# Layer 0's attentions: three PSUM banks in turn for coarse scores, one for results

**Profile.** One profiled execution on the slowest core, in us unless ns is written; L12 is line 12 of the kernel. 1 busy time (PEld: TensorE's weight loads), 2 busy tenths in 40 slices (PEclk: granted clock), 3 DMA queues, 4 the chain that ended last, 5 costly groups with the idle time before them and its releaser, 6 DMA issues. The chain is left out here.

```text
span 1633.6 us, 31279 instructions
## 1 busy us (share of the span) xinstructions
PE 1381.9 (85%) x12955; PEld 738.3 (45%) x12955; DVE 706.1 (43%) x1743; ACT 668.3 (41%) x933; POOL 359.5 (22%) x425
## 2 busy tenths in 40 slices
PE   5897997787999479278889898899678989898998
PEld 2554543453655368143453353335433543443345
DVE  6537661645663611153742662200546623743102
ACT  1343453143445222044565664222334656563222
POOL 5309300705700072300460003000000640003000
PEclk9898998798999679689999999999889999899999
DMA  2000001000000721200000003000000000011000
GB/s 74 2 2 2 2 2 47 1 2 1 3 2 2 266 56 48 55 1 0 2 2 0 1 2 117 0 0 0 22 0 0 3 1 1 1 70 48 0 0 14
DMA packets 14610, 34.89 MB, mean 21 GB/s; under 512 B 2785, under 2 KB 9666, under 8 KB 13906
## 3 DMA queue, kind: packets, MB, share of 16 engines
q1 hardware_dynamic: 11010, 27.44, 4.7%
q0 software_dynamic: 3456, 5.37, 1.2%
HBM read 27.44 MB, written 5.36 MB: 20 GB/s over the span
## 5 line engine op out<-in xcount | busy, mean ns | idle before, releaser
L828 ACT ACTIVATE prob<-ps 128x1024 f32<-128x1024 f32 (+1 forms) x320 | 282.9, 936 | 315.8 <-PE ps L799 254.5
L734 DVE TENSOR_REDUCE negrows<-ps 128x2 f32<-128x512 f32 x384 | 244.9, 686 | 88.1 <-PE ps L960 50.7
L842 POOL TENSOR_TENSOR kept<-prob,const 128x256 f32<-128x256 f32 x128 | 89.2, 729 | 402.5 <-ACT prob L828 364.0
L881 PE MATMUL ps<-prob,const 128*32 128x256 f32 (+1 forms) x2560 | 162.2, 366 | 0.0
L881 PE MATMUL ps<-prob,v 128*32 128x256 f32 (+1 forms) x1792 | 114.0, 349 | 1.0 <-ACT prob L828 1.0
L670 POOL TENSOR_SCALAR rounded_qk<-ya,early 128x256 bf16<-128x256 f32 x64 | 61.1, 959 | 242.3 <-ACT ya L503 126.5
L881 PEld LDWEIGHTS ps<-prob,const 128*32 128x32 f32 x2560 | 77.7, 111 | 49.9 <-issue 15.5
L1782 PE MATMUL ps<-xn,early 128*128 128x512 f32 x192 | 92.9, 613 | 5.1 <-ACT q L1878 5.1
L715 PE MATMUL ps<-rounded_qk 32*128 32x256 bf16 (+1 forms) x768 | 73.2, 276 | 20.5 <-DVE negrows L728 12.0
L388 ACT ACTIVATE sq<-ps 128x512 f32<-128x512 f32 x48 | 28.7, 597 | 140.2 <-PE ps L359 140.1
L734 DVE TENSOR_REDUCE maxes<-ps 128x3 f32<-128x384 f32 x128 | 64.1, 551 | 36.9 <-PE ps L715 36.9
(11 more groups left out here) (315 smaller groups left out, 2352.5 us busy)
## 6 DMA issues: line engine op xcount, KB each, us to landing
early<-in_feed SPq DMA_DIRECT2D x2, 3072.0 KB, 10.8
early<-in_moe SPq DMA_DIRECT2D x8, 512.0 KB, 10.5
late<-in_late SPq DMA_DIRECT2D x1, 3885.0 KB, 21.4
xw<-in_xT SPq DMA_DIRECT2D x3, 512.0 KB, 3.8
v<-x_kept SPq DMA_DIRECT2D x3, 512.0 KB, 7.9
early<-in_early SPq DMA_DIRECT2D x1, 1248.0 KB, 6.7
results<-xn SPq DMA_DIRECT2D x4, 270.0 KB
results<-xw SPq DMA_DIRECT2D x4, 270.0 KB
```

The source lines that it names most:

```text
L734: op = dve.tensor_reduce(to, src, AX.X, ALU.max, negate=True)
L828: act.activation(K.prob[:, slot(n, i), :, 0:w], K.ra_pair(part.name, "t", b, h)[:, :, 0:w], ACT.Exp, scale=scale).then_inc(*K.ra.free((par ...
L842: pool.tensor_tensor(K.kept[:, i, a, :, :], src, K.C("upper").unsqueeze(1).broadcast_to((P, 2, P)), ALU.mult).then_inc(*K.m.done("kept", p ...
L881: mm = pe.matmul(bank[32 * j:32 * j + 32, at + q0:at + q1], ones if at else value, moving, start=(first and step == 0), stop=(last and ste ...
```

**Starting point.**

| what | value |
|---|---|
| median of 3 runs | 1633.55 us (1628.02 to 1634.42) |
| the profiled execution, time / span | 1635.22 us / 1633.6 us |
| TensorE busy, share of span | 1381.9 us, 85% |
| VectorE / ScalarE / GpSimd busy | 706.1 / 668.3 / 359.5 us |
| 35 to 90 us (A, first pass): TensorE / VectorE / ScalarE busy | 46.09 / 34.60 / 18.23 us, granted clock 0.81 |
| 122 to 190 us (mostly B): the same | 57.46 / 49.28 / 24.68 us, granted clock 0.92 |
| 190 to 250 us (mostly C): the same | 57.20 / 36.90 / 31.21 us, granted clock 1.00 |

**Computes.**

```python
# A: self-attention, pages of 32 tokens
scores = jnp.einsum('bqhd,bkhd->bhqk', q, k) * scale
scores = jnp.where(allowed[None, None], scores, jnp.finfo(scores.dtype).min)
out = jnp.einsum('bhqk,bkhd->bqhd', jax.nn.softmax(scores, axis=-1), v).reshape(B, T, E)
return out @ wo
# B: causal, and C: cross
att = jnp.where(causal[None, None], jnp.einsum('bhqd,bhkd->bhqk', q, k) * scale, -jnp.inf)
y = jnp.einsum('bhqk,bhkd->bhqd', jax.nn.softmax(att, axis=-1), v)
attc = jnp.einsum('bhqd,bhkd->bhqk', qc, kc) * scale
y = y + jnp.einsum('bhqk,bhkd->bhqd', jax.nn.softmax(attc, axis=-1), vc)
return y.transpose(0, 2, 1, 3).reshape(x.shape[0], T, C) @ Wp + bp
```

**Patch.** The class `Ring` keeps a bank for each claim, counted from the last `restart`. Two rings are added over the same banks 0 to 3 that `rv` and `ro` use: `rs` (banks 0 to 2) for the coarse scores of turns 5 and later and for the turned maxima after the first, and `rw` (bank 3) for the results. At turn 0 TensorE waits until `rv` and `ro` are all freed. VectorE divides a turn's result one turn earlier, between the third and the fourth maximum. For A and C, TensorE sends the first pair of scores ahead of the values part of the weighing, as B did already. The projection of B and C takes C first.

```diff
+    def all_freed(self):
+        return self.marks.sem(self.name + "_freed"), len(self.claimed)
...
+        self.rs = Ring(marks, "rs", banks[0:3])
+        self.rw = Ring(marks, "rw", banks[3:4])
...
-def coarse(K, at, g, j):
-    return K.ro if GROUPS * at + g < AHEAD and j >= 2 else K.rv
+THREE = ('A', 'B', 'C')
+def coarse(K, name, at, g, j):
+    if GROUPS * at + g < AHEAD:
+        return K.ro if j >= 2 else K.rv
+    return K.rs if name in THREE else K.rv
+def maxima_ring(K, name, at):
+    return K.rs if at and name in THREE else K.rv
+def results_ring(K, name):
+    return K.rw if name in THREE else K.ro
...
 # stream_pe
+    three = turns[0][0].name in THREE
+    if three:
+        K.rs.restart()
     for u, (part, at, b, g) in enumerate(turns):
         exact(part, at, b, g)
         if g == GROUPS - 1 and u + 1 < len(turns):
             coming, cat, cb, _ = turns[u + 1]
             turn_pe(K, pe, coming.name, coming.kind, cat, cb)
-        if u and part.kind != "causal":
+        if u and part.kind != "causal" and not three:
             weigh_pe(K, pe, turns, u - 1, wide, values, 0)
+        if u == 0 and three:
+            pe.wait_ge(*K.rv.all_freed())
         if u + AHEAD < len(turns):
             scores(*turns[u + AHEAD], PAIRS[0])
-        if u and part.kind == "causal":
+        if u == 0 and three:
+            pe.wait_ge(*K.ro.all_freed())
+        if u and (part.kind == "causal" or three):
             weigh_pe(K, pe, turns, u - 1, wide, values, 0)
...
+    if three:
+        pe.wait_ge(*K.rs.all_freed())
+        K.ro.restart()
...
 # stream_dve
-            if j == 1 and u >= 2:
+            if three and j == 2 and u:
+                finish(u - 1)
+            if not three and j == 1 and u >= 2:
                 finish(u - 2)
-    finish(len(turns) - 2)
+    if not three:
+        finish(len(turns) - 2)
     finish(len(turns) - 1)
...
 # layer0_pe
-    gather_pe(K, pe, "wp_cross", [K.W0("wp"), K.W0("wp")], lambda i, s: K.parts["BC"[i]].out[:, half(s)],
-              lambda i, s: divided(K, "BC"[i], s))
+    gather_pe(K, pe, "wp_cross", [K.W0("wp"), K.W0("wp")], lambda i, s: K.parts["CB"[i]].out[:, half(s)],
+              lambda i, s: divided(K, "CB"[i], s))
```

More of the change, by code:

```diff
@@ L90, in __init__, with restart @@
         self.marks, self.name, self.banks, self.shared = marks, name, banks, shared
-        self.claimed, self.order = {}, []
-        self.freed_count = 0
+        self.begin()
     def begin(self):
-        self.claimed, self.freed_count = {}, 0
+        self.claimed, self.banks_of, self.freed_count, self.first = {}, {}, 0, 0
+    def restart(self):
+        self.first = len(self.claimed)
     def claim(self, *key):
@@ L99, in claim @@
         self.claimed[key] = len(self.claimed)
+        self.banks_of[key] = (self.claimed[key] - self.first) % len(self.banks)
         return self.bank(*key)
     def bank(self, *key):
-        n = len(self.banks)
-        return self.banks[self.claimed[key] % n]
+        return self.banks[self.banks_of[key]]
     def pair(self, key):
@@ L290, in __init__ @@
         self.ra = Ring(marks, "ra", banks[4:8])
+        self.rs = Ring(marks, "rs", banks[0:3])
+        self.rw = Ring(marks, "rw", banks[3:4])
     def begin(self, where):
         self.m.begin(where)
-        for r in (self.rv, self.ro, self.ra):
+        for r in (self.rv, self.ro, self.ra, self.rs, self.rw):
             r.begin()
@@ L666, in band_pool @@
         old, oat, ob, og = turns[n - len(TURNS)]
-        pool.wait_ge(*(coarse(K, oat, og, 3).full(old.name, "s", ob, 4 * og + 3) if form == "rough" else
+        pool.wait_ge(*(coarse(K, old.name, oat, og, 3).full(old.name, "s", ob, 4 * og + 3) if form == "rough" else
                        K.ra.full(old.name, "t", ob, 4 * og + 3)))
@@ L687, in rough_keys_dve @@
         dve.tensor_copy(part.rough[:, half(s)], part.key[:, half(s)]).then_inc(*K.m.done("rounded", part.name, s))
-def coarse(K, at, g, j):
-    return K.ro if GROUPS * at + g < AHEAD and j >= 2 else K.rv
+THREE = ('A', 'B', 'C')
[7 more added lines that the diff above has]
+    return K.rw if name in THREE else K.ro
 def narrow_scores_pe(K, pe, part, at, b, g, pair):
-    name, kind, ring = part.name, part.kind, coarse(K, at, g, pair[0])
+    name, kind, ring = part.name, part.kind, coarse(K, part.name, at, g, pair[0])
     banks = [ring.claim(name, "s", b, 4 * g + j) for j in pair]
@@ L721, in narrow_maxima_dve @@
 def narrow_maxima_dve(K, dve, part, at, b, g, j):
-    name, kind, h, ring = part.name, part.kind, 4 * g + j, coarse(K, at, g, j)
+    name, kind, h, ring = part.name, part.kind, 4 * g + j, coarse(K, part.name, at, g, j)
     bank, out = ring.bank(name, "s", b, h), K.negrows[:, at % 2, :, 32 * j + g]
@@ L743, in join_dve @@
     wide = K.negrows[:, at % 2].rearrange("p a (j x) -> p a j x", j=4)[:, :, :, 0:GROUPS]
-    dve.wait_ge(*coarse(K, at, GROUPS - 1, 3).freed(part.name, "s", b, HEADS - 1))
+    dve.wait_ge(*coarse(K, part.name, at, GROUPS - 1, 3).freed(part.name, "s", b, HEADS - 1))
     dve.tensor_copy(wide[:, 0], m[:, :, :, 0]).then_inc(*K.m.done("joined", part.name, b, 0))
@@ L749, in turn_pe @@
 def turn_pe(K, pe, name, kind, at, b):
-    bank = K.rv.claim(name, "m", b)
+    ring = maxima_ring(K, name, at)
+    bank = ring.claim(name, "m", b)
     if kind == "page":
@@ L754, in turn_pe @@
     else:
-        pe.wait_ge(*coarse(K, at, GROUPS - 1, 3).freed(name, "s", b, HEADS - 1))
-    if K.rv.reused(name, "m", b):
-        pe.wait_ge(*K.rv.room(name, "m", b))
+        pe.wait_ge(*coarse(K, name, at, GROUPS - 1, 3).freed(name, "s", b, HEADS - 1))
+    if ring.reused(name, "m", b):
+        pe.wait_ge(*ring.room(name, "m", b))
     for a in range(2):
         mm = pe.transpose(bank[:, tile(a)], K.negrows[:, at % 2, a, :], K.C("ident"))
-    mm.then_inc(*K.rv.fill(name, "m", b))
+    mm.then_inc(*ring.fill(name, "m", b))
 def turned_dve(K, dve, name, at, b, last):
-    dve.wait_ge(*K.rv.full(name, "m", b))
+    ring = maxima_ring(K, name, at)
+    dve.wait_ge(*ring.full(name, "m", b))
     if last:
         dve.wait_ge(*K.ra.full(last[0], "t", last[1], HEADS - 1))
-    dve.tensor_copy(K.shift[:, at % 2, :], K.rv.bank(name, "m", b)[:, 0:SEQ]).then_inc(*K.rv.free((name, "m", b)))
+    dve.tensor_copy(K.shift[:, at % 2, :], ring.bank(name, "m", b)[:, 0:SEQ]).then_inc(*ring.free((name, "m", b)))
 def narrow_exact_pe(K, pe, part, at, b, g):
@@ L775, in narrow_exact_pe @@
     if g == 0:
-        pe.wait_ge(*K.rv.freed(name, "m", b))
+        pe.wait_ge(*maxima_ring(K, name, at).freed(name, "m", b))
     pe.wait_ge(*K.m.since("banded_exact", name, b, g))
@@ L815, in used @@
     if wide or g == GROUPS - 1:
-        return K.ro.full(part.name, "o", (b, g) if wide else b)
+        return results_ring(K, part.name).full(part.name, "o", (b, g) if wide else b)
     return K.m.since("weighed", part.name, b, g)
@@ L851, in weigh_pe @@
     first, last = wide or g == 0, wide or g == GROUPS - 1
+    ring = results_ring(K, name)
     if stage == 0:
-        bank = K.ro.claim(*key) if first else K.ro.bank(*key)
+        bank = ring.claim(*key) if first else results_ring(K, part.name).bank(*key)
         if b == 0 and g == 0:
@@ L857, in weigh_pe @@
         pe.wait_ge(*K.ra.freed(name, "t", b, 4 * g + 3))
-        if first and K.ro.reused(*key):
-            pe.wait_ge(*K.ro.room(*key))
-    bank = K.ro.bank(*key)
+        if first and ring.reused(*key):
+            pe.wait_ge(*ring.room(*key))
+    bank = results_ring(K, part.name).bank(*key)
     ones = K.C("ones")[:, 0:32] if wide else K.C("own8")[:, 32 * g:32 * g + 32]
@@ L888, in weigh_pe @@
     if last:
-        mm.then_inc(*K.ro.fill(*key))
+        mm.then_inc(*ring.fill(*key))
     else:
@@ L896, in sums_act @@
     part, at, b, _ = turns[n]
-    bank, r = K.ro.bank(part.name, "o", b)[:, SEQ:], K.recip[:, at % 2, :]
-    act.wait_ge(*K.ro.full(part.name, "o", b))
+    bank, r = results_ring(K, part.name).bank(part.name, "o", b)[:, SEQ:], K.recip[:, at % 2, :]
+    act.wait_ge(*results_ring(K, part.name).full(part.name, "o", b))
     if at >= 2:
         old, _, ob, _ = turns[n - 2 * GROUPS]
-        act.wait_ge(*K.ro.freed(old.name, "o", ob))
+        act.wait_ge(*results_ring(K, old.name).freed(old.name, "o", ob))
     act.activation(r, bank, ACT.Ln).then_inc(*K.m.done("logs", part.name, b))
@@ L909, in divide_dve @@
     part, at, b, _ = turns[n]
-    dve.wait_ge(*K.ro.full(part.name, "o", b))
+    dve.wait_ge(*results_ring(K, part.name).full(part.name, "o", b))
     dve.wait_ge(*K.m.since("recip", part.name, b))
-    dve.tensor_tensor(part.out[:, seq(b)], K.ro.bank(part.name, "o", b)[:, 0:SEQ], K.recip[:, at % 2, :],
-                      ALU.mult).then_inc(*K.ro.free((part.name, "o", b)))
+    dve.tensor_tensor(part.out[:, seq(b)], results_ring(K, part.name).bank(part.name, "o", b)[:, 0:SEQ], K.recip[:, at % 2, :],
+                      ALU.mult).then_inc(*results_ring(K, part.name).free((part.name, "o", b)))
```

(26 more changed lines are left out.)

**Outcome.** Change in run time: -1.6%.

The kernel after takes 1607.09 us, the median of 4 runs (1605.18 to 1609.26), against 1633.99 us for the kernel before (4 runs, 1628.02 to 1635.86). The ratio is 0.9837, with a 95% interval of 0.9809 to 0.9865: 26.9 us faster. The prediction was 1621.5 us, with a range of 1611 to 1633, so the way was right and the size less than half.

The account below looks back on a forecast made before the run. The prediction took TensorE as nearly full, idling in the two-bank hand-over with VectorE. Gains of 4 and 5 us, less about 1 and 0.7, left about 7 a pass; two passes' 14 was taken as 12: 1621.5 us, between 1611 and 1633.

Parts of the forecast that it names:

- The first attention gives 4 us in each pass.: First attention of layer 0: half of TensorE's 8.0 us of waits for maxima would go, 4 us a pass.
- About 1 us in the cross turns.: Cross turns of layer 0's attentions: a gain of about 1 us, within 5 us for the other two attentions.
- Five waits of 0.26 us where causal turns run beside cross scores, and 3.0 us for the turned maxima.: Second and third attentions: with three banks, five 0.26 us waits and 3.0 us of waits for turned maxima would go.
- ScalarE's exponentials come close to setting the same period.: Layer 0's attentions: exponentials hold the exact scores' four banks and nearly set the period, so no more gain was counted.
- About 1 us for the waits at turn 0, and 0.7 us for a matmul that now follows the last division.: Costs set against the gain: two turn 0 waits, about 1 us; once, the projection's matmul after the last division, 0.7.
- VectorE, dividing early, might hold TensorE up at every batch end.: Strongest opposing case: 1.2 us at all 24 batch ends, 29 us, giving 1651 us; slower by over 0.5%: chance 0.08.

**Why the prediction was right in direction and half in size.**

**The main cause.** The third bank for coarse scores and the new order of TensorE's work gain together what neither gains alone. The new banks (with the early division and the projection's order) without the new order of scores took 14.9 us off, the new order with two banks cost 3.0 us, and both together took 26.9 us off: about 15 us come only from the two together. On top of the banks the order is worth 11.0 us. It saves TensorE two changes between tiles of 32 x 128 (scores) and 128 x 32 (weighing) in each turn, about 0.1 us each, and it puts the scores into the time in which the values would wait for the single result bank, 0.33 us at a batch end of the first attention. The price of a change is read from the starts of matmuls in the traces. The run that put two changes back, by sending the first pair of heads one by one, lost 30 us, but contains the lost sharing of the array too.

The prediction forecast 12 us, all from shorter waits for VectorE, and had no term for the order at all. That is the step that failed. It passed over the line of the change that sends the first pair of scores ahead of the values in the first and in the cross attention. The weight loads' idle time there is put down to "issue", as no other engine ends it, and so it stands in no row of waits for VectorE. That the 12 us lie near the banks' 14.9 is partly luck, as terms that were too large and too small offset each other.

**"The first attention gives 4 us in each pass."** The end of its first pass moved from 106.95 to 100.93 us, 6.0 us. The steady batch went from 15.01 to 13.12 us. The banks alone brought it to 14.18 and the end to 104.31 us. So of the 4 us forecast for the banks 2.6 came, and the larger rest of the 6.0 is the order: the plain turn fell from 3.47 to 3.21 us with the banks and to 3.00 with both.

**"About 1 us in the cross turns."** This term was the most mis-sized. Three batches with cross turns went from 16.34 + 16.39 + 16.33 to 14.37 + 14.80 + 14.80 us, 5.1 us a pass. With the banks alone they took 14.90 + 15.88 + 15.88 us, so 2.4 us are the banks' and 2.7 the order's: even the banks' share was over twice the term. The prediction took a TensorE that is busy almost without a break for one with nothing to give. But the busy time covered two needless changes of tiles per turn, and the turns still had room above what ScalarE allows. With scores in the midst of the values, the way from the exact scores to the row sums took 2.32 us; with scores behind the exact scores it took 2.08.

**"Five waits of 0.26 us where causal turns run beside cross scores, and 3.0 us for the turned maxima."** The mechanism was right. Where causal turns run beside cross scores the period fell from 3.70 to 3.50 us, 0.20 a turn. One of the five waits, the first, stayed in the kernel after. The mixed batch went from 15.83 to 14.48 us, and the full causal ones from 15.10 and 15.11 to 14.37. A kernel that kept everything but held the scores for the copy of the turned maxima again lost 0.59 us in every batch and 8.9 us in all. The prediction had counted this wait for the causal part alone. In the first and the cross attention the old order hid it behind the values, and the new order lays it open: with the new order on two banks TensorE waited 0.6 us for the copy after batch ends of both, where the kernel before had no such wait. The third bank closed it again.

**"ScalarE's exponentials come close to setting the same period."** Right as a mechanism, but as the reason to count no more it capped the sum too low: plain turns fell from 3.47 to 3.00 us in the first attention and from 3.86 to 3.59 in the cross one (3.73 with the banks alone). Plain causal turns are 3.50 us long in both kernels, so the causal part gained at its batch ends only. Cross turns stopped at 3.59 us, which is also the period of the last cross turns of the kernel before, where no scores are left to send. ScalarE's timeline of the kernel after, in the cross attention, shows it:

```profile
207.26 1.94 ACT L852 ACTIVATE prob<-ps 128x1024 f32<-128x1024 f32 x2 [0.59 <-PE ps L823]
...
210.85 1.94 ACT L852 ACTIVATE prob<-ps 128x1024 f32<-128x1024 f32 x2 [1.65 <-PE ps L823]
...
214.44 1.94 ACT L852 ACTIVATE prob<-ps 128x1024 f32<-128x1024 f32 x2 [1.65 <-PE ps L823]
```

The exact scores need all four of their banks, so a turn is 1.94 us of exponentials and 1.65 us until the next scores are there.

**"About 1 us for the waits at turn 0, and 0.7 us for a matmul that now follows the last division."** Neither came. The causal batch that holds turn 0 took 14.85 us before and 14.78 after, both at a granted clock of 0.87. The second pair of scores at turn 0 waited 1.38 us for VectorE before and 0.84 after. That the batch gained only 0.07 us, and not the 0.73 of the next ones, is no cost of the change: the wait for the first copy, 0.6 us, stands in both kernels. The projection's two additions start 0.96 and 2.67 us after the last division in the kernel before, and 0.95 and 2.67 in the kernel after. TensorE's timeline of the kernel before shows that both products of the second half already stood behind that division, as their bank was the one that it freed:

```profile
262.63 0.42 DVE L912 TENSOR_TENSOR late<-ps,weighed 128x256 f32<-128x256 f32 x1 [12.51 <-ACT weighed L904]
263.11 0.47 PEld L1113 LDWEIGHTS ps<-yc,early 128*128 128x128 f32 x2 [0.39 <-DVE late L912]
```

**"VectorE, dividing early, might hold TensorE up at every batch end."** It didn't in the kernel after, whose divisions show no idle time in front in the steady batches. It was no empty fear, though: with the new banks and the old order the values waited 0.33 us for the division in the first attention and 0.17 in the cross one.

**What stays open.** The profiled execution after is 30.1 us shorter than the one before; 25.2 us of that lie in layer 0's attentions (its last addition starts at 534.17 and at 508.94 us). The other 4.9 us lie in layers that the change doesn't touch, and nothing here explains them; the medians differ by 26.9, and executions of one kernel by 4 us and more. No run has the single result bank, the early division or the projection's order alone, so their shares of the banks' 14.9 us are open.

**What to carry to other kernels.**

Before costing a change, list every reordering in the diff, and look for the changes of tile shape that it adds or saves, where the weight loads show idle time put down to "issue". Price them by the starts of the matmuls with and without a change, about 0.1 us here, and not by that idle time of 0.2 to 0.4 us, in which matmuls still run. The waits blamed on VectorE were only a part of what a busy TensorE had to give. Ask whether a new buffer and a new order need each other: here the order alone lost 3 us, the buffer alone gained 15, both gained 27. Then look for what limits the stage next, in a stretch where the present bottleneck is absent: the last cross turns of the kernel before, with no scores left to send, showed the floor of 3.59 us beforehand.

**What the runs showed of the hardware.**

In these traces the weight loads idle for 0.41 us when TensorE goes from 128 x 32 tiles to 32 x 128 tiles, and for 0.21 us on the way back, or 0.33 after float32 exact scores. Between float32 and bf16 work in the same 32 x 128 tiles the gap is none to 0.18 us. The Trainium skill, "TensorEngine Tiling (Array Packing)", section Key Properties, says that a change of tiling mode drains TensorE, while a change of tile within a mode does not. The gaps agree with it. Between the starts of matmuls a change added 0.11 us (0.57 against 0.46 behind eight weighing matmuls, 0.97 against 0.86 behind the exact scores). Two further changes of tiles per turn, made by sending the first pair of heads one by one around the values, took 30 us more, which agrees too but contains a half-filled array as well.

A single head's coarse scores were followed by the weighing after 0.31 us, two heads' sent together after 0.33: the second head's work in its own rows of the array cost next to nothing.

The first batch of the second attention took 14.78 us in the first pass and 17.41 in the second pass of the same kernel. The granted clock over those stretches was 0.87 and 0.67 of the full 2.4 GHz, a mix of its two levels; in both cases TensorE had been busy for 8 of the 15 us before, so that doesn't explain the difference. Batches are therefore best compared where the granted clock is 1.00.
